# Turning the rows of the first feed-forward pass by transposing transfers instead of on TensorE

## The chip, the cores and the metric

The kernel runs on one core of one Trainium2 chip. The metric is device time in microseconds of one execution. One execution was also profiled; all positions in the trace (such as 672.4 us) are microseconds from the start of that execution's span.

## The reference

The input `x` is 8 batches of 512 rows of 512 numbers. The model is one layer: `x = x + attention(layernorm(x), ctx)` with 16 heads and a band mask, and then `x = x + ffn(layernorm(x))`. The feed-forward part, which is where the change lies, works on quantised values:

```python
def quant_linear(x, w, b):              # applied twice: w1 is 2048 x 512, w2 is 512 x 2048
    xq, s_in = quant_act_uint8(x)       # one scale for the whole of x: max(x) / 255, rounded, clipped
    wq, s_w = quant_weight_int8_perchannel(w)
    bq = quant_bias_int32(b, s_in, s_w)
    return jnp.einsum('btd,fd->btf', xq, wq) + bq

h = relu(quant_linear(layernorm(x), w1, b1))
x = x + quant_linear(h, w2, b2)
```

The scale of the second product's input is the maximum over all of `h`, so the first product of all batches has to be finished before the second can begin.

## The kernel before, in words

The kernel has three stages. Attention over the 8 batches runs to about 663 us of the trace. The first feed-forward pass (672.4 to 793.8 us) multiplies the rounded rows by `w1`. The second pass rounds the hidden values and multiplies them by `w2` until the end.

The first pass goes through 8 batches (`for n in range(B)`), and in each through 16 feature tiles f (FT = 16) of 128 features. For a tile, TensorE makes 4 products (k = 0 to 3, each 128 features by 512 rows, bf16) into one of four PSUM banks, f % 4, in `first_product` (L921 to L932). VectorE takes each bank, adding zero and keeping the maximum of each feature, and writes it as float32 to SBUF (L1460): 6 of 16 tiles of a batch stay in SBUF (`kept`), 10 go into `ring` buffers, from where SP stores them to DRAM, one transfer for each quarter q of a batch (L531, 512 or 768 KB). TensorE may be 4 tiles ahead of VectorE at most (`acc1_taken`).

TensorE needs the rows of a batch with the model dimension on the partitions. The rows lie in SBUF the other way round, so each tile of 128 rows by 512 numbers has to be turned, in four blocks of 128 x 128. During batch n the rows of batch n + 1 are made ready, one row tile q in each quarter of the pass (4 feature tiles):

1. SP has loaded the float32 rows of that tile from DRAM (`load_x1`, L474, 256 KB), two batches ahead.
2. VectorE normalises and rounds them to uint8 (`x_round`, L1427). This stands in VectorE's order ahead of its taking of tile f = 4q, and behind its taking of tile 4q - 1.
3. ScalarE casts them to bf16 into `xqb[:, q]` (`to_bf16`, L1040).
4. TensorE turns the four blocks into PSUM by products with the identity (`turn_x`, `turn_tile`, L825). This stands behind tile f = 4q + 2.
5. ScalarE places the turned tile from PSUM in `xqT` (`x_place`, L1055). `xqT` has two halves, and batch n reads half n % 2.

TensorE begins batch n + 1 when all four row tiles of it are placed (`x_placed`). In the first three batches (n = 0, 1, 2), TensorE also turns one tile of `w2` in each quarter, behind f = 4q + 3 (L825 too), and ScalarE rounds, casts and places it (L1107, L1112, L1117). After batch 4 VectorE rounds the biases `b1` (L1469 to L1483) before it goes on. Batch 0's own rows are turned by TensorE ahead of the pass.

SP's program is one queue in the order in which it is written. In the pass it is, for each batch n and quarter q: the load of row tile q of batch n + 2, once `x_round` for batch n + 1 has freed its place; then the store of quarter q of batch n, once VectorE has taken tile 4q + 3. ScalarE issues no transfer in this stage, and GpSimd has nothing to do in it.

Of the kernel before, what the change touches and what calls it, by code (L numbers as in the profile page):

```python
# [31 lines left out]
P = 128  # L32
# [33 lines left out]
def build(nc, x, ctx_in, wq, bq, wk, bk, wv, bv, wo, bo, w1, b1, w2, b2, out):  # L66
    B, S, D = x.shape
    F = w1.shape[0]
    DK = D // HEADS
    KT = D // P  # L70
    HG = P // DK
    TT = S // P
    FT = F // P
# [80 lines left out]
    def number(kinds, b, use):  # L154

        return len([1 for _, (kind, _) in ring_uses[:ring_number[b, use]] if kind[0] in kinds])

    BEFORE_GROUPS = count(before_loop, GROUPS)
    BEFORE_OTHERS = count(before_loop, OTHERS)
    ALL_OTHERS = len([1 for _, (kind, _) in ring_uses if kind[0] in OTHERS])  # L160

    def ring_place(b, use):
# [3 lines left out]
    with ExitStack() as stack:  # L166
        def sem(name):
            return stack.enter_context(nc.semaphore(name))
# [5 lines left out]
        def sb(name, shape, dt, where=None):  # L174
            size = (math.prod(shape[1:]) * BYTES[dt] + 31) // 32 * 32
            here = at[0] if where is None else where
            if where is None:
                at[0] += size
            return nc.alloc_sbuf_tensor_at(name, shape, dt, offset=here)
# [89 lines left out]
        xq8 = sb("xq8", [P, TT, D], U8)  # L269
        xqb = sb("xqb", [P, TT, D], BF16)  # L270
# [11 lines left out]
        QT = FT // 4  # L282
# [10 lines left out]
        xqT = sb("xqT", [P, KT, 2 * S], BF16, xqT_at)  # L293
# [31 lines left out]
        def x_bank(number):  # L325

            return (banks_67 + banks_45)[number] if number < TT else banks_67[number % 2]
# [65 lines left out]
        x_int8, x_bf16, x_turned, x_placed = (sem(f"x_{n}") for n in ("int8", "bf16", "turned", "placed"))  # L393
# [4 lines left out]
        acc1_ready = sem("acc1_ready")  # L398
        acc1_taken = sem("acc1_taken")
        zero_ready = sem("zero_ready")  # L400
        wide_ready, row_turned = sem("wide_ready"), sem("row_turned")
        rows_ready = sem("rows_ready")
        h_out = [sem(f"h_out{q}") for q in range(QT)]
        h_back = [[sem(f"h_back{g}_{q}") for q in range(QT)] for g in range(2)]
        h8_ready = sem("h8_ready")
# [13 lines left out]
        def _(sp):  # L419
# [53 lines left out]
            def load_x1(i, t):  # L473
                sp.dma_start(x1_in[:, t, :], x1_dram[bass.ds(i * TT + t, 1), :, :].rearrange("n p d -> p (n d)")  # L474
                             ).then_inc(x1_back[t], 16)
# [49 lines left out]
            for n in range(B - 1):  # L525
                for q in range(QT):
                    if n + 2 < B:
                        sp.wait_ge(x_int8, (n + 1) * TT + (q + 1))
                        load_x1(n + 2, q)
                    sp.wait_ge(acc1_taken, n * FT + (4 * q + 4))  # L530
                    sp.dma_start(h_dram[n, q, :, 0:GROUP[q], :], ring[q][:, :, :]).then_inc(h_out[q], 16)  # L531

# [152 lines left out]
        def _(pe):  # L685
# [17 lines left out]
            def cut(i, n=P):  # L703
                return slice(i * n, (i + 1) * n)
# [117 lines left out]
            def turn_tile(src, place, bank, number, widened, turned):  # L822
                pe.wait_ge(widened, number + 1)
                for k in range(4):
                    tr = pe.transpose(bank.bitcast(BF16)[:, cut(k)], src[:, place, cut(k)], ident_b[:, :])  # L825
                tr.then_inc(turned, 1)

            def turn_x(number):

                if number >= TT:  # L830
                    pe.wait_ge(x_placed, number - 1)
                turn_tile(xqb, number % TT, x_bank(number), number, x_bf16, x_turned)

            def turn_w2(number):
                if number >= 2:
                    pe.wait_ge(w2_placed, number - 1)
                turn_tile(wb, number % 2, banks_45[number % 2], number, w2_bf16, w2_turned)
# [77 lines left out]
            for t in range(TT):  # L915
                turn_x(t)
                if t % 2 == 1:
                    idle_products(3, banks[:, 0, :], w1T)

            def first_product(n):  # L920
                pe.wait_ge(x_placed, n * TT + TT)  # L921
                for f in range(FT):

                    if n * FT + f >= 4:
                        pe.wait_ge(acc1_taken, n * FT + (f - 3))
                    for k in range(KT):
                        mm = pe.matmul(banks[:, f % 4, :], w1T[:, k, cut(f)], xqT[:, k, cut(n % 2, S)],  # L927
                                       start=(k == 0), stop=(k == KT - 1))
                    mm.then_inc(acc1_ready, 1)
                    if f % 4 == 2 and n < B - 1:  # L930
                        turn_x(n * TT + (TT + f // 4))
                    if f % 4 == 3 and W2_AHEAD + n * FT // 4 < W2_PARTS:  # L932
                        turn_w2(W2_AHEAD + n * FT // 4 + f // 4)

            for n in range(B):
                first_product(n)
# [38 lines left out]
        def _(act):  # L975
# [60 lines left out]
            def to_bf16(dst, src, number, ring, rounded, widened, turned):  # L1036
                act.wait_ge(rounded, number + 1)
                if number >= ring:
                    act.wait_ge(turned, number + 1 - ring)
                act.copy(dst[:, number % ring, :], src[:, number % ring, :]).then_inc(widened, 1)  # L1040
# [12 lines left out]
            def x_place(i, t):  # L1053
                act.wait_ge(x_turned, i * TT + (t + 1))
                act.copy(xqT[:, :, i % 2 * S + t * P:i % 2 * S + (t + 1) * P],  # L1055
                         x_bank(i * TT + t).bitcast(BF16)[:, 0:4 * P].rearrange("p (k n) -> p k n", k=4)
                         ).then_inc(x_placed, 1)
# [46 lines left out]
            def w2_round(n):  # L1104

                m, g = divmod(n, FT // 4)
                own.link(act, act.activation(w8[:, n % 2, :], w2_nat[:, m, g * 512:(g + 1) * 512], ACT.Identity,  # L1107
                                             scale=inv_w2[:, m:m + 1]))

                if n >= 2:  # L1110
                    act.wait_ge(w2_turned, n - 1)
                act.copy(wb[:, n % 2, :], w8[:, n % 2, :]).then_inc(w2_bf16, 1)  # L1112

            def w2_place(n):
                m, g = divmod(n, FT // 4)
                act.wait_ge(w2_turned, n + 1)
                act.copy(w2T[:, 4 * g:4 * g + 4, m * P:(m + 1) * P],  # L1117
                         banks_45[n % 2].bitcast(BF16)[:, 0:4 * P].rearrange("p (k n) -> p k n", k=4)
                         ).then_inc(w2_placed, 1)
# [12 lines left out]
            def first_pass(n):  # L1132

                for t in range(TT):
                    part = W2_AHEAD + n * FT // 4 + t
                    if n < B - 1:
                        to_bf16(xqb, xq8, n * TT + (TT + t), TT, x_int8, x_bf16, x_turned)
                    if part < W2_PARTS:
                        w2_round(part)
                    if n < B - 1:  # L1140
                        x_place(n + 1, t)
                    if part < W2_PARTS:
                        w2_place(part)

            for n in range(B):
                first_pass(n)
# [440 lines left out]
```

## Time and profile before

| | |
|---|---|
| Median of 3 runs | 917.61 us (917.1 to 918.65) |
| The profiled execution's own time | 918.19 us |
| Its span, first to last instruction | 916.4 us |
| Busy: PE, VectorE, ScalarE, GpSimd | 877.0, 728.3, 560.1, 434.4 us |
| Mean granted TensorE clock | 0.995 |
| Moved by DMA over the span | 114.00 MB, mean 124 GB/s |

Busy time is an average over stages of different kinds, so a change in one stage has to be read from that stage's stretch. "PE" is TensorE's products, "PEld" its weight loads, which overlap them; DVE is VectorE, ACT is ScalarE, POOL is GpSimd, SPq and ACTq are the queues from which SyncE and ScalarE issue transfers. A product's duration in the rows is longer than the pace at which products follow each other, because they are pipelined; the chain of waits shows the pace.

### The profile page before, as it was taken

The numbers are of one execution on the slowest core, as the hardware profiler recorded it, in microseconds if no ns is written. First come the engines' busy times: TensorE is split into PE (matmuls) and PEld (weight loads), VectorE is DVE, ScalarE is ACT, GpSimd is POOL, SyncE is SP. The second block draws the span as 40 slices with busy tenths as digits, with TensorE's granted clock in tenths as the row PEclk, the third lists the DMA queues.
The fourth block names the chain that finished last, engine by engine and source line by source line (L and its number), as shares of the span: only waits on it lengthen the run. The fifth ranks groups of instructions, "written<-read, shape, count | busy, mean of one in ns | idle before, by whom it ended". The sixth has DMA issues, their size and how long they took to land.

```text
span 916.4 us, 19585 instructions
## 1 busy us (share of the span) xinstructions
PE 877.0 (96%) x6860; PEld 596.4 (65%) x6860; DVE 728.3 (79%) x2225; ACT 560.1 (61%) x1703; POOL 434.4 (47%) x485
## 2 busy tenths in 40 slices
PE   7899999999999999999999999998999999999997
PEld 7677767777777777776777777775755544444443
DVE  5667678878778888887987887876678888788898
ACT  4556656665565656656665665766567533299983
POOL 2447755874875677586577668655600000000001
PEclk9999999999999999999999999999999999999999
DMA  9500210130222212032032021006356666779973
GB/s 305 178 1 2 93 59 24 59 139 24 71 92 70 70 64 88 25 104 93 24 117 93 14 68 62 13 25 232 103 167 236 241 222 224 253 253 334 348 273 115
DMA packets 49425, 114.00 MB, mean 124 GB/s; under 512 B 8112, under 2 KB 8112, under 8 KB 48304
## 3 DMA queue, kind: packets, MB, share of 16 engines
q1 hardware_dynamic: 48272, 112.75, 35.5%
q8 instruction: 55, 0.90, 0.4%
q14 instruction: 42, 0.34, 0.1%
q10 hardware_dynamic: 1056, 0.00, 0.1%
HBM read 77.61 MB, written 35.13 MB: 123 GB/s over the span
## 4 chain that ended last, share of the span: by engine, by line
PE 59%; DVE 22%; issue 10%; ACT 7%; DMA 1%; POOL 1%; SPq 0%; ACTq 0%; DVEq 0%
PE banks L694 19%; PE banks L927 12%; PE banks L959 11%; PE banks L799 5%; ACT probs L1019 4%; PE banks L788 4%; PE banks L818 4%; DVE neg_max L1279 3%; DVE banks L1266 3%; PE banks L735 3%; DVE pT L1288 2%; DVE banks L1274 2%; DVE res_stats L1253 1%; DMA c_nat<-in_ctx 1%; PE banks L825 1%
## 5 line engine op out<-in xcount | busy, mean ns | idle before, releaser
L626 POOL TENSOR_TENSOR pT<-pT,sides_T 128x512 f32<-128x512 f32 x128 | 165.5, 1293 | 127.5 <-ACT pT L1029 126.1
L1019 ACT ACTIVATE probs<-banks,neg_max 128x128 f32<-128x128 f32 x512 | 181.3, 371 | 38.5 <-DVE neg_max L1279 35.9
L635 POOL TENSOR_TENSOR probs<-probs,recip 128x512 f32<-128x512 f32 x128 | 134.2, 1058 | 68.6 <-DVE recip L1284 68.0
L1266 DVE COPY_PREDICATED banks<-below,banks 128x256 f32<-128x256 int32 x256 | 96.7, 423 | 73.8 <-issue 73.3
L1029 ACT COPY pT<-banks 128x512 f32<-128x512 f32 x128 | 75.1, 587 | 111.3 <-PE banks L799 111.3
L927 PE MATMUL banks<-xqT,w1T 128*128 128x512 bf16 x512 | 117.2, 379 | 0.0
L959 PE MATMUL banks<-w2T,hq 128*128 128x512 bf16 x492 | 106.7, 379 | 1.9 <-DVE hq L1519 1.9
L1019 ACT ACTIVATION_READ_ACCUMULATOR probs<-banks,neg_max 128x1 f32 x512 | 107.4, 210 | 0.0
L1279 DVE TENSOR_REDUCE neg_max<-banks 128x2 f32<-128x256 f32 x256 | 95.8, 416 | 0.0
L818 PE MATMUL banks<-pT,v 128*32 128x128 f32 x2048 | 82.9, 279 | 12.6 <-DVE pT L1288 11.5
L1288 DVE TENSOR_TENSOR pT<-banks,sides_T 128x512 f32<-128x512 f32 x128 | 87.1, 680 | 4.3 <-ACT pT L1029 4.0
L959 PEld LDWEIGHTS banks<-w2T,hq 128*128 128x128 bf16 x492 | 48.0, 98 | 60.2 <-DVE hq L1519 1.5
L818 PEld LDWEIGHTS banks<-pT,v 128*32 128x32 f32 x2048 | 48.4, 109 | 55.2 <-issue 37.3
L799 PE MATMUL banks<-ident,probs 128*128 128x128 f32 x512 | 83.9, 286 | 0.4 <-POOL probs L635 0.3
L927 PEld LDWEIGHTS banks<-xqT,w1T 128*128 128x128 bf16 x512 | 48.1, 98 | 51.4 <-ACT xqT L1055 1.2
L788 PE MATMUL banks<-k_group,q_group 32*128 32x256 f32 x1024 | 73.3, 400 | 3.6 <-ACT q_group L1007 3.6
L799 PEld LDWEIGHTS banks<-ident,probs 128*128 128x128 f32 x512 | 53.6, 140 | 34.8 <-issue 26.0
L977 ACT ACTIVATE aT_hi<-banks 128x128 fp32r<-128x128 f32 x128 | 35.7, 279 | 52.0 <-PE banks L818 51.6
L1460 DVE CUSTOM_DVE_ANT_0 ring<-banks,zero 128x512 f32<-128x512 f32 x80 | 55.3, 692 | 10.6 <-PE banks L927 10.3
L675 POOL PARTITION_ALL_REDUCE sc<-sc x1 | 0.4, 351 | 128.4 <-DVE sc L1492 128.4
L788 PEld LDWEIGHTS banks<-k_group,q_group 32*128 32x128 f32 x1024 | 46.3, 184 | 19.1 <-issue 10.2
L680 POOL TENSOR_TENSOR x_res<-x_res,b_row 128x512 f32<-128x512 f32 x2 | 4.5, 2276 | 110.2 <-DVE hq L1519 110.2
(179 smaller groups left out, 2003.7 us busy)
## 6 DMA issues: line engine op xcount, KB each, us to landing
h_groups<-ring SPq DMA_DIRECT2D x14, 768.0 KB, 3.8
c_nat<-in_ctx SPq DMA_DIRECT2D x8, 1024.0 KB, 7.4
x_rows<-res SPq DMA_DIRECT2D x32, 256.0 KB, 2.0
x_in<-x_rows SPq DMA_DIRECT2D x32, 256.0 KB, 4.0
x_res<-x_rows SPq DMA_DIRECT2D x32, 256.0 KB, 4.8
h_groups<-ring SPq DMA_DIRECT2D x14, 512.0 KB, 2.9
x_nat<-in_x SPq DMA_DIRECT2D x8, 768.0 KB, 4.9
res<-in_x SPq DMA_DIRECT2D x24, 256.0 KB, 3.7
```

Of the source, the lines that this page charges most:

```text
L626: pool.tensor_tensor(pT[:, 2, :].rearrange("p (h q) -> p h q", h=HG), pT[:, 0, :].rearrange("p (h q) -> p h q", h=HG), sides_T[:, 1, :].un ...
L635: pool.tensor_tensor(probs[:, r, :, :], probs[:, r, :, :], recip[:, r, :].unsqueeze(2).to_broadcast([P, HG, P]), ALU.mult).then_inc(probs_ ...
L694: mm = pe.matmul(bank, a, c, start=(n == 0), stop=(n == 3 * len(steps) - 1))
L788: mm = pe.matmul(o, q_group[rows, c % 2, cut(j + n)], k, start=True, stop=True, tile_position=(h * DK, 0))
L799: tr = pe.transpose(turn_bank[:, cut(h)], probs[:, u % 4, h, :], ident[:, :])
L818: mm = pe.matmul(value_bank[h * DK:(h + 1) * DK, :], vN[:, parity, t, first:first + DK], pT[:, 1 + i, cut(h)], start=(i == 0), stop=(i == ...
L927: mm = pe.matmul(banks[:, f % 4, :], w1T[:, k, cut(f)], xqT[:, k, cut(n % 2, S)], start=(k == 0), stop=(k == KT - 1))
L959: mm = pe.matmul(sum_bank(k, t), hq[:, (k * FT + f) % HQ, cut(t)], w2T[:, f, :], start=(f == 0), stop=(f == FT - 1))
L1019: last = act.activation(probs[:, r, h, :], score_bank[h][:, n * 2 * P:n * 2 * P + P], ACT.Exp, scale=-1.0, bias=neg_max[:, r, h:h + 1], ac ...
L1266: last = dve.copy_predicated(four[:, :, 0, :], below[:, :].bitcast(I32).unsqueeze(1).to_broadcast([P, 2, P]), four[:, :, 1, :])
L1279: dve.tensor_reduce(neg_max[:, r:r + 2, h], four[:, :, 0, :], AX.X, ALU.min).then_inc(max_ready, 1)
L1288: dve.tensor_tensor(pT[:, 1, :].rearrange("p (h q) -> p h q", h=HG), turn_bank.rearrange("p (h q) -> p h q", h=HG), sides_T[:, 0, :].unsqu ...
```

## The change

The rows of batch 0 are turned as before. For batches 1 to 7, steps 4 and 5 above are replaced: SP issues four transposing transfers for each row tile, one for each block of 128 x 128 bf16 (32 KB), from `xqb` directly to `xqT`, both in SBUF. They stand in SP's order between the load and the store of the same quarter. They wait for ScalarE's cast of the tile and for the end of the products of batch n - 1, which read the same half of `xqT`. Each row tile has a semaphore `x_over[q]`; TensorE waits for all four at the start of each batch from 1 on, and ScalarE's cast waits for `x_over[t]` of the batch before, since the transfer reads `xqb`.

```diff
+        x_over = [sem(f"x_over{q}") for q in range(QT)]
...
@@ SP
                     if n + 2 < B:
                         sp.wait_ge(x_int8, (n + 1) * TT + (q + 1))
                         load_x1(n + 2, q)
+
+                    sp.wait_ge(x_bf16, (n + 1) * TT + (q + 1))
+                    sp.wait_ge(acc1_ready, max(n * FT, 1))
+                    for k in range(KT):
+                        sp.dma_start(xqT[:, k, (n + 1) % 2 * S + q * P:(n + 1) % 2 * S + (q + 1) * P],
+                                     xqb[:, q, k * P:(k + 1) * P], transpose=True).then_inc(x_over[q], 16)
                     sp.wait_ge(acc1_taken, n * FT + (4 * q + 4))
                     sp.dma_start(h_dram[n, q, :, 0:GROUP[q], :], ring[q][:, :, :]).then_inc(h_out[q], 16)
@@ TensorE
             def turn_x(number):
-                if number >= TT:
-                    pe.wait_ge(x_placed, number - 1)
                 turn_tile(xqb, number % TT, x_bank(number), number, x_bf16, x_turned)
...
             def first_product(n):
-                pe.wait_ge(x_placed, n * TT + TT)
+                if n == 0:
+                    pe.wait_ge(x_placed, TT)
+                else:
+                    for q in range(TT):
+                        pe.wait_ge(x_over[q], 16 * KT * n)
...
-                    if f % 4 == 2 and n < B - 1:
-                        turn_x(n * TT + (TT + f // 4))
@@ ScalarE
                     if n < B - 1:
-                        to_bf16(xqb, xq8, n * TT + (TT + t), TT, x_int8, x_bf16, x_turned)
+                        act.wait_ge(x_int8, n * TT + (TT + t) + 1)
+                        if n > 0:
+                            act.wait_ge(x_over[t], 16 * KT * n)
+                        else:
+                            act.wait_ge(x_turned, t + 1)
+                        act.copy(xqb[:, t, :], xq8[:, t, :]).then_inc(x_bf16, 1)
                     if part < W2_PARTS:
                         w2_round(part)
-                    if n < B - 1:
-                        x_place(n + 1, t)
```

## Rows read from the trace of the kernel before

**Rows 1.** Busy time by stretch: us, then each engine's busy time, granted clock, DMA share, GB/s.

```profile
672.30:793.80 121.50, 119.74 (x675) 58.86 (x675) 102.32 (x325) 55.06 (x92) 0.00 (x0) 1.00 0.65 228
```

**Rows 2.** Groups by line, 672.3 to 793.8 us: busy us, mean ns | idle before, its releaser.

```profile
L927 PE MATMUL banks<-xqT,w1T 128*128 128x512 bf16 x512 | 117.2, 379 | 0.0
L1040 ACT CAST xqb<-xq 128x512 bf16<-128x512 uint8 x28 | 17.3, 617 | 30.1 <-DVE xq L1427 30.1
L1055 ACT COPY xqT<-banks 128x512 bf16<-128x512 bf16 x28 | 16.4, 585 | 16.4 <-PE banks L825 16.4
L825 PE MATMUL banks<-ident_b,xqb 128*128 128x128 bf16 x112 | 10.8, 219 | 1.8 <-ACT xqb L1040 1.8
```

**Rows 3.** The chain that ended last, pieces in order: start, us, what.

```profile
672.40 2.63 PE banks L927 x12
675.03 0.22 PE banks L825 x4
675.26 0.86 PE banks L927 x4
676.12 0.22 PE banks L825 x4
...
764.20 0.22 PE banks L825 x4
764.42 3.45 PE banks L927 x16
...
779.13 13.83 PE banks L927 x64
```

**Rows 4.** ScalarE's timeline: start, us, instruction, idle before it; casts of row tiles.

```profile
677.35 0.62 ACT L1040 CAST xqb<-xq 128x512 bf16<-128x512 uint8 x1 [0.38 <-DVE xq L1427]
685.15 0.62 ACT L1040 CAST xqb<-xq 128x512 bf16<-128x512 uint8 x1 [0.39 <-DVE xq L1427]
...
770.19 0.62 ACT L1040 CAST xqb<-xq 128x512 bf16<-128x512 uint8 x1 [1.47 <-DVE xq L1427]
777.55 0.62 ACT L1040 CAST xqb<-xq 128x512 bf16<-128x512 uint8 x1 [1.47 <-DVE xq L1427]
```

**Rows 5.** Timelines of SP's and ScalarE's queues: start, us of issuing, the transfer.

```profile
0.78 0.48 ACTq L1061 DMA_DIRECT2D bk_c<-in_L_xattn_bk  x1
1.30 0.58 ACTq L1061 DMA_DIRECT2D bq_c<-in_L_xattn_bq  x1
...
655.33 0.43 SPq L515 DMA_DIRECT2D b_c<-in_L_ffn_b  x1
655.81 1.37 SPq L516 DMA_DIRECT2D b_c<-in_L_ffn_b  x1
...
734.72 0.32 SPq L531 DMA_DIRECT2D h_groups<-ring  x1
746.21 0.34 SPq L474 DMA_DIRECT2D x_in<-x_rows  x1
```

**Rows 6.** Transfers by kind: count, KB each, median us from issue to landing.

```profile
x_rows<-res SPq DMA_DIRECT2D x32, 256.0 KB, 2.0
x_nat<-in_x SPq DMA_DIRECT2D x16, 128.0 KB, 2.7
b_c<-in_L_ffn_b SPq DMA_DIRECT2D x1, 8.0 KB, 3.2
...
h_groups<-ring SPq DMA_DIRECT2D x14, 768.0 KB, 3.8
x_in<-x_rows SPq DMA_DIRECT2D x24, 256.0 KB, 3.8
```

**Rows 7.** Timeline around VectorE's rounding of the biases, after batch 4.

```profile
751.66 0.55 DVE L1427 TENSOR_SCALAR xq<-x_in,x_mean_var,n_a 128x512 uint8<-128x512 f32 x1
753.01 0.38 PE L825 MATMUL banks<-ident_b,xqb 128*128 128x128 bf16 x4 [1.76 <-ACT xqb L1040]
```

**Rows 8.** TensorE's timeline before and at two long gaps.

```profile
8.75 2.40 PE L850 MATMUL banks<-ident 128*128 128x128 f32 x20
13.82 3.35 PE L735 MATMUL banks<-ident,c_nat 128*128 128x128 f32 x16 [2.67 <-DMA c_nat<-in_ctx]
...
905.94 4.48 PE L969 MATMUL banks<-w2T,hq 128*128 128x512 bf16 x20
```

**Rows 9.** Busy time by stretch, columns as in the first group; the seventh figure is the clock.

```profile
13.00:14.00 1.00, 0.18 (x1) 0.19 (x2) 0.92 (x7) 0.00 (x0) 0.00 (x0) 0.64 1.07 393
14.00:15.00 1.00, 1.00 (x6) 1.00 (x6) 0.17 (x1) 0.03 (x1) 0.00 (x0) 0.50 1.04 383
16.00:17.00 1.00, 1.00 (x7) 1.00 (x7) 0.91 (x2) 0.74 (x2) 0.00 (x0) 0.66 1.05 387
...
912.00:914.00 2.00, 0.00 (x0) 0.00 (x0) 1.87 (x3) 0.00 (x0) 0.00 (x0) 1.00 0.61 239
```

## The prediction

> **What bounds the kernel now.** I read the page first for the stages, then the busy time of the stretch that the change touches, then its groups by line, the chain of waits through it, and the timelines of ScalarE and SP beside it. In the first pass TensorE is busy 119.74 of 121.50 us and VectorE 102.32 [rows 1]. The chain says the same: it lies on L927 and L825, one piece behind the other. A turned tile (4 instructions) costs 0.22 us of the chain, at either of the two places where tiles are turned, and products follow at 13.83 / 64 = 0.216 us [rows 3], though a turning instruction is listed with 219 ns and a product with 379 [rows 2]. So the pass is TensorE's pace, and the price of a turn is its share of the chain.
>
> **When the rows of the next batch are ready.** Call B the start of a batch's products. B of batch 6 is 764.42 + 4 x 0.216 = 765.28, since the piece of 16 products begins with tile 15 of batch 5; B of batch 0 is 672.40 [rows 3]. The last cast of batch 6 ends at 777.55 + 0.62 = 778.17, so 12.89 us behind B; that of batch 0 ends at 685.77, 13.37 behind B. The second cast of a batch ends 5.53 behind B (770.81) and 5.57 (677.97) [rows 4]. Today the last turn (behind f = 14) follows the last cast within a tile, and TensorE goes on.
>
> **What goes.** 28 row tiles (112 instructions) are turned in the pass [rows 2], 28 x 0.224 = 6.3 us of the chain (the chain prints 0.22; its starts, 675.03 to 675.26, give the third digit). ScalarE's 28 placings, 16.4 us, go too, but ScalarE is busy 55.06 of 121.50 us [rows 1, 2], with 30.1 us idle before the casts alone, and the casts are released by VectorE's rounding: worth nothing on the path. The cast's new wait, for transfers of a batch before, is met long before. Once, after batch 4, VectorE is held by the biases; the first rounding comes at 751.66 and TensorE idles 1.76 us before the turn that waits for it [rows 7]. That wait goes as well: TensorE may then fill four banks, and any stall at the batch's start lies beside VectorE's block. Take 1.8. Together -8.1 us.
>
> **What comes.** Per quarter SP issues 4 transfers more, 112 in all. No row shows a transposing transfer, so both its prices are bounded.
>
> Issue, per transfer: plain ones in this pass take 0.32 and 0.34 us, the least in the trace; those cut into single elements take 0.43, 1.37, 0.48 and 0.58, mean 0.72 [rows 5]. A transposition handles two-byte elements, so I take the mean of these four, 0.72, and keep 0.32 and 1.37 as ends.
>
> Landing, from the issue of the last one: 2.0 us for a 256 KB store, 2.7 for a 128 KB load, 3.2 for a transfer by elements, and 3.8 for the loads of this pass, which lie behind the stores [rows 6]. The block is small, and the store and the load ahead of it are issued about 3 us before the last transposing one. I take 2.7, with ends 2.0 and 3.8.
>
> The Trainium skill (Advanced Engine Details and Errata, section X-Bar Transpose (TRN2)) says that transposing transfers are as fast as ordinary ones, at 350 to 400 GB/s. By it the 128 KB of a row tile would take some 0.4 us as an estimate, and landing would stay near its least. The Trainium skill (DMA: Bandwidth & Descriptors, section Rules for kernel authors) speaks against the change: below 64 KB one pays mostly overhead. No row of this trace has a transposing transfer to test either.
>
> **The sum.** Two paths lead to the last landing of a batch, both with 0.05 us from cast to SP (SP's load at 746.21 follows a rounding as quickly).
>
> Path 1, the last cast. Without three earlier turns (3 x 0.224) it ends at B + 12.22 in a late batch (n = 3 to 6) and B + 12.70 in an early one (n = 0 to 2). Then 0.05, three issues of 0.72 and 2.7 for the fourth: B + 17.13 and B + 17.61.
>
> Path 2, SP itself. A quarter of TensorE's pace is 16 products, 3.45 us. SP has 4 x 0.72 + 0.32 + 0.34 = 3.54 to issue, so it falls slightly behind. From the second cast (B + 5.31 late, B + 5.35 early, one turn less): 0.05 + 2.88 + 0.66 + 2.88 + 0.66 + 2.16 + 2.7 = 11.99, so B + 17.30 and B + 17.34.
>
> TensorE has done its 64 products at B + 13.83, and in an early batch also four turned tiles of w2, B + 14.73. The stall at the start of the next batch is therefore 17.30 - 13.83 = 3.47 us, four times, and 17.61 - 14.73 = 2.88, three times: +22.5 us. It repeats, as the next casts are tied to TensorE through VectorE's takings. The edges of the pass don't move otherwise: batch 0's rows are turned as before, and after batch 7 everything shifts as one.
>
> +22.5 - 8.1 = +14.4. The profiled execution took 918.19 us (span 916.4 and 1.8 around it): 932.6. The median of the runs is 0.6 below it, so 932.0.
>
> At the low ends (0.32, 2.0): path 1 gives B + 15.23 and B + 15.71, stalls 1.40 and 0.98, +8.5 - 8.1 = +0.4, so 918.0. At the high end of issue (1.37, 2.7): path 2 is 9.38 + 11 x 1.37 = B + 24.45, stalls 10.6 and 9.8, +71.8 - 8.1 = +63.7, so 981.3. With 3.8 for landing in place of 2.7, 7.7 more than the forecast: 940.
>
> **The rivals.**
>
> *SP's issuing is the bound.* Beyond about 0.7 us per transfer each further 0.1 us costs 11 x 0.1 per batch, 7.7 us in all. At 1.0 us: 954; at 1.37: 981. For it: the one row at 1.37, and that SP has only 3.45 us a quarter. Against: three of the four rows by elements are below 0.6. The same would come from the rings if a transfer were cut so finely that the 0.65 share [rows 1] went past 1. 27%.
>
> *No stall, faster.* The block never leaves SBUF; if four transfers were issued and landed in TensorE's 13.83 - 12.27 = 1.56 us behind the last cast, nothing would stall. Only the turns would be gone, and half of the 1.8 (TensorE then waits for banks instead): 917.6 - 7.2 = 910.4. With a for issue and L for landing, it decides at 3a + L of about 2.7 us (7 stalls of 1.1 us eat the 8.1). For: memory on the chip at both ends. Against: no transfer of the trace lands in under 2.0 us [rows 6]. 9%.
>
> *Break-even.* The low ends, 918.0; 7%.
>
> *The clock falls in the stalls.* With a gap of 2.67 us listed before 13.82, the clock stands at 0.64, then 0.50 until about 16.3 [rows 8, 9]: level 1.2 GHz in place of 2.4, for 2.5 us after TensorE resumed, so 1.25 us lost. After the last product (910.4) it was still 1.00 to 914 [rows 8, 9], a longer gap than my stalls, so I don't charge it. If it came each time: 7 x 1.25 = 8.8, so 941. 9%.
>
> **How the numbers follow.** Forecast as worked out, stall at every batch's start, 921 to 950: 48%, predicted 932. The rivals as above. Low end of the range: 916, just below break-even, leaving most of the faster case out. High end: 982, the row at 1.37. Faster by over 0.2% (about what a measurement of this kernel can tell from no change): 9%. Within 0.2%: 7%. Slower: 84%, the sum of the rest.
>
> **What would show it.** Right: in the profile of the changed kernel, idle time before L927 (its weight loads) released by transfers into xqT, seven times, about 3 us each, and chain pieces of DMA xqT there; a batch lasting about 17.4 us in place of 14.7 and 15.6; L825 with xqb only 16 times; SP's row of a transposing transfer near 0.7 us with landing near 2.7; VectorE busy as long as before with more idle before L1460. Wrong: no such idle time (faster); a SP timeline without a gap and a landing of the first tiles late too (issue or rings as bound, then h_out or the loads may come late as well); clock below 1.00 in the pass. If one transfer lands in well under 1 us, or takes well over 1.4 us to issue, the forecast fails on that term.

## The result and the profile after

The changed kernel takes 1003.62 us in the median of 4 runs (1001.77 to 1006.0); the kernel before, measured again beside it, 918.13 us. The ratio is 1.0925, with a 95% interval of 1.0906 to 1.0945. The profiled execution took 1001.77 us, span 1000.0, against a span of 916.4 before: 83.6 us more.

The first pass alone accounts for it. This is the busy time of its stretch in the changed kernel (length, PE, PEld, DVE, ACT, POOL, granted clock, DMA share, GB/s), to be set beside [rows 1]:

```profile
672.30:877.60 205.30, 128.57 (x564) 56.28 (x564) 103.15 (x326) 39.21 (x64) 0.00 (x0) 0.83 0.49 153
```

The stretch is 83.8 us longer, the DMA share has fallen from 0.65 to 0.49, and VectorE does the same 102 to 103 us of work. So no engine and no ring is full; something in a queue is. The groups by line of the changed kernel (L936 was L927, L1150 is the cast that was at L1040) and the transposing transfer's own rows name it (x112: least, median and longest ns of issuing):

```profile
L936 PE MATMUL banks<-xqT,w1T 128*128 128x512 bf16 x512 | 127.2, 412 | 76.7 <-DMA xqT<-xqb 76.7
L1150 ACT CAST xqb<-xq 128x512 bf16<-128x512 uint8 x28 | 17.3, 617 | 101.0 <-DVE xq L1438 101.0
...
L535 SPq DMA_TRANSPOSE xqT<-xqb x112: 1094/1232/1812, 673.5 to 858.1; - x112
DMA to landing us min/median/max: 2.2/2.4/5.1
```

TensorE waits 76.7 us for transfers into `xqT`, in seven stalls, where [rows 2] had none. SP needs 1.23 us to issue one. TensorE's timeline shows the stalls (the number in brackets is the idle time before the row) and SP's queue shows batch 3 between two of them:

```profile
699.38 5.14 PE L936 MATMUL banks<-xqT,w1T 128*128 128x512 bf16 x16 [12.25 <-DMA xqT<-xqb]
726.36 5.30 PE L936 MATMUL banks<-xqT,w1T 128*128 128x512 bf16 x16 [10.59 <-DMA xqT<-xqb]
753.18 15.90 PE L936 MATMUL banks<-xqT,w1T 128*128 128x512 bf16 x64 [10.27 <-DMA xqT<-xqb]
780.54 15.87 PE L936 MATMUL banks<-xqT,w1T 128*128 128x512 bf16 x64 [11.46 <-DMA xqT<-xqb]
```

```profile
753.03 5.47 SPq L535 DMA_TRANSPOSE xqT<-xqb  x4
759.48 0.32 SPq L538 DMA_DIRECT2D h_groups<-ring  x1
759.94 0.54 SPq L475 DMA_DIRECT2D x_in<-x_rows  x1
760.59 5.63 SPq L535 DMA_TRANSPOSE xqT<-xqb  x4
766.27 0.58 SPq L538 DMA_DIRECT2D h_groups<-ring  x1
766.89 0.44 SPq L475 DMA_DIRECT2D x_in<-x_rows  x1
767.43 5.23 SPq L535 DMA_TRANSPOSE xqT<-xqb  x4
772.71 0.58 SPq L538 DMA_DIRECT2D h_groups<-ring  x1
773.33 0.43 SPq L475 DMA_DIRECT2D x_in<-x_rows  x1
773.86 5.34 SPq L535 DMA_TRANSPOSE xqT<-xqb  x4
```

From 760.59 on SP has no gap. A batch takes 780.54 - 753.18 = 27.36 us, where it took 14.7 before. The granted clock (seventh figure) falls within each stall and stays low into the next batch, as the stretches of the changed kernel show:

```profile
770.00:780.50 10.50, 0.00 (x0) 0.00 (x0) 0.28 (x1) 0.62 (x1) 0.00 (x0) 0.70 0.43 130
780.60:783.80 3.20, 3.20 (x8) 1.07 (x9) 0.70 (x2) 0.00 (x0) 0.00 (x0) 0.50 0.73 228
...
758.50:767.00 8.50, 8.50 (x42) 3.85 (x40) 7.80 (x26) 1.38 (x3) 0.00 (x0) 1.00 0.44 144
```

0.50 is the 1.2 GHz level. A batch's 64 products take 15.9 us on TensorE instead of the 13.97 that the experiments below show at full clock.

The account: 76.7 us of stalls, 14.0 of low clock (each group of products behind a stall against the same group at full clock, 3.61 us for 16 and 13.97 for 64: 1.53, 1.69, 1.93, 1.90, 2.03, 2.15, 2.78), less 6.3 for 28 turned tiles and 1.8 for the wait at the biases, is 82.6, against 83.6 of span. The rest is about what seven stalls leave out, as each is counted from the end of a product that is listed with 0.38 us while products follow at 0.22: 7 x 0.16 = 1.1, an estimate.

### The profile page after: what moved, and what is told of

Same layout as the page of the kernel before. It is cut to its first block, busy times and chain, and to the rows that moved or that the text cites. A ratio compares the mean times of both kernels' runs of the same rounds, so it can differ in the third digit from the quotient of the medians.

```text
span 1000.0 us, 19452 instructions
## 1 busy us (share of the span) xinstructions
PE 887.2 (89%) x6748; PEld 595.0 (59%) x6748; DVE 728.6 (73%) x2225; ACT 544.4 (54%) x1675; POOL 434.7 (43%) x485
## 4 chain that ended last, share of the span: by engine, by line
PE 53%; DVE 20%; issue 10%; SPq 7%; ACT 6%; DMA 3%; POOL 1%; ACTq 0%; DVEq 0%
PE banks L701 18%; PE banks L936 10%; PE banks L966 10%; SPq L535 6%; PE banks L806 4%; ACT probs L1026 4%; PE banks L795 4%; PE banks L825 4%; DVE neg_max L1290 3%; DVE banks L1277 3%; PE banks L742 3%; DVE pT L1299 2%; DMA xqT<-xqb 2%; DVE banks L1285 1%; DVE res_stats L1264 1%
## 5 line engine op out<-in xcount | busy, mean ns | idle before, releaser
L936 PE MATMUL banks<-xqT,w1T 128*128 128x512 bf16 x512 | 127.2, 412 | 76.7 <-DMA xqT<-xqb 76.7
L936 PEld LDWEIGHTS banks<-xqT,w1T 128*128 128x128 bf16 x512 | 52.6, 105 | 146.4 <-issue 95.2
L1471 DVE CUSTOM_DVE_ANT_0 kept<-banks,zero 128x512 f32<-128x512 f32 x48 | 32.9, 689 | 73.2 <-PE banks L936 73.2
L1150 ACT CAST xqb<-xq 128x512 bf16<-128x512 uint8 x28 | 17.3, 617 | 101.0 <-DVE xq L1438 101.0
```

## The experiments

Each run is the changed kernel with the one difference that is named; in the runs by row tile, the tiles left out are handled as in the kernel before. The diffs are shortened to the lines that matter. One caution on the changed kernel's chain of waits: at 712.61 it goes from VectorE's rounding over a cast to SP (713.73), though SP was issuing without a gap from 706.39 on. The step is an inferred releaser, and SP's timeline is the better witness of a full queue.

**One transfer for a row tile, and two.** The destination's block dimension takes several blocks of 128 columns.

```diff
-for k in range(KT):
-    sp.dma_start(xqT[:, k, rows], xqb[:, q, k * P:(k + 1) * P], transpose=True)
+for k in range(0, KT, 4):          # 2 in the run with pairs
+    sp.dma_start(xqT[:, k:k + 4, rows], xqb[:, q, k * P:(k + 4) * P], transpose=True)
```

> The changed kernel with one transposing transfer for each row tile of 128 x 512 in place of four of 128 x 128: 28 in the pass instead of 112, the same bytes. Theory 1, issue costs by the transfer: 1.2 to 1.6 us each, SP has some 2.3 us to issue per quarter and is no bound; only the last cast's path is left, landing at about B + 12.3 + 2.6 = 14.9 in a late batch, so stalls of about 1 us and 912 to 920 us. Theory 2, issue costs by the bytes or by pieces of a fixed size: 4.9 us each, the queue is as full as before and the time stays at 995 to 1005.

> The changed kernel with two transposing transfers of 128 x 256 for each row tile. Theory 1 (by the transfer): 1.2 to 1.6 us each, landing of a tile one issue later than with one transfer, so stalls near 2.2 us and 920 to 928 us. Theory 2 (by size): 2.5 us each, 995 to 1005 us. A mixed law, a + b per block, shows as a value between, and with the one-transfer run gives both a and b.

Measured: one transfer 932.46 us (926.6 to 937.09; ratio 1.014, interval 1.0102 to 1.0178); pairs 947.03 us in one run. Issue and landing of the transfer, first with one, then with pairs:

```profile
L535 SPq DMA_TRANSPOSE xqT<-xqb x28: 1189/1376/2188, 675.1 to 795.6; - x28
DMA to landing us min/median/max: 2.4/4.0/5.1
```

```profile
L535 SPq DMA_TRANSPOSE xqT<-xqb x56: 1179/1242/1936, 672.7 to 804.7; - x56
DMA to landing us min/median/max: 2.3/3.2/5.0
```

The medians for blocks of 32, 64 and 128 KB are close, 1.23, 1.24 and 1.38 us: issue is paid by the transfer. 71 of the 85 us are gone with the count. But the times are above what theory 1 gave. What is left in the run with one transfer is seven stalls of 1.63 to 3.08 us, and a clock that falls behind some:

```profile
710.92 3.61 PE L936 MATMUL banks<-xqT,w1T 128*128 128x512 bf16 x16 [2.73 <-DMA xqT<-xqb]
728.01 13.97 PE L936 MATMUL banks<-xqT,w1T 128*128 128x512 bf16 x64 [2.22 <-DMA xqT<-xqb]
761.85 16.87 PE L936 MATMUL banks<-xqT,w1T 128*128 128x512 bf16 x64 [3.08 <-DMA xqT<-xqb]
781.59 15.55 PE L936 MATMUL banks<-xqT,w1T 128*128 128x512 bf16 x64 [2.87 <-DMA xqT<-xqb]
```

**Plain copies of the same blocks.**

```diff
-    xqb[:, q, k * P:(k + 1) * P], transpose=True)
+    xqb[:, q, k * P:(k + 1) * P])
```

> The changed kernel with its 112 transfers as plain copies of the same 32 KB blocks from xqb to xqT, so the rows arrive unturned and the output is not the reference's. Theory 1, the transposing form is what is dear: issue near 0.32 us, landing near 2.0, so stalls near 1.0 to 1.4 us and 916 to 921 us. Theory 2, 112 small transfers are dear in any form: issue near 1.2 us and 990 to 1005 us.

Measured: 948.46 us in one run. The transfer's rows in that kernel:

```profile
L535 SPq DMA_DIRECT2D xqT<-xqb x112: 464/612/993, 671.3 to 806.7; - x112
DMA to landing us min/median/max: 1.8/2.5/3.9
```

Between the theories: a plain copy of this shape costs 0.61 us to issue, not 0.32, and the transposing form twice that. The run is also a test of my sum, since 0.61 is close to the 0.72 that I had assumed. The stalls are 3.59, 4.02, 3.25, 3.98, 3.98, 4.47 and 2.71, together 26.0, where the sum gave 22.5 at 0.72 and would give 19.5 at 0.61. The low clock behind them costs 13.6 more (such as 5.30 for the first 16 products instead of 3.61). I had charged nothing for the clock.

The same kernel shows what the neighbours cost in a full queue. Behind copies without a gap a store takes 0.59 us and a load 0.43; after a wait of SP the store takes 0.33:

```profile
675.56 2.62 SPq L535 DMA_DIRECT2D xqT<-xqb  x4
678.23 0.59 SPq L538 DMA_DIRECT2D h_groups<-ring  x1
694.60 0.33 SPq L538 DMA_DIRECT2D h_groups<-ring  x1
```

These are the prices that they have in the changed kernel too (0.58 and 0.43), so it is not the transposing form that makes them dearer.

**Idle products in the stalls.**

```diff
+    idle_products(45, banks[:, 6, :], w1T)     # n > 0, ahead of the waits
     for q in range(TT):
         pe.wait_ge(x_over[q], 16 * KT * n)
```

> The changed kernel with 45 products that nobody reads (into bank 6) at the start of each batch from 1 on, ahead of the waits for the transfers; they fill some 9.7 us of the 10 to 12 us stall. Theory 1, the low clock behind a stall lies on the path, because SP's second group waits for the first quarter's products: the first 16 products take 3.45 us instead of 5.1 to 5.3, and each batch gets 1.7 us shorter, so 988 to 992 us. Theory 2, SP's queue alone sets the period: clock at 1.00, but 999 to 1004 us as before.

Measured: 1001.71 us in one run, mean clock 0.989 instead of 0.959. The products held the clock in four of the seven batches, those from 728.12, 782.64, 809.22 and 863.40. The outcome is theory 2's. Two of the held batches in a row, and the start of the next, in which the clock fell again:

```profile
782.64 13.97 PE L937 MATMUL banks<-xqT,w1T 128*128 128x512 bf16 x64 [1.80 <-DMA xqT<-xqb]
809.22 13.97 PE L937 MATMUL banks<-xqT,w1T 128*128 128x512 bf16 x64 [2.89 <-DMA xqT<-xqb]
836.18 16.87 PE L937 MATMUL banks<-xqT,w1T 128*128 128x512 bf16 x64 [3.28 <-DMA xqT<-xqb]
```

These two lasted 26.6 and 27.0 us, against 27.1 and 27.1 for the same batches of the changed kernel; the held batch from 728.12 lasted 27.3 against 26.8. So at most 0.5 us came back, where theory 1 gave 1.7. SP issued without a gap from 782.48 to 809.06, 26.6 us for one batch. That is the floor (4 x (5.3 + 1.2) = 26 by the sum), and the low clock mostly lies beside it.

**Loads and stores moved to GpSimd, without and with idle products.**

```diff
-    load_x1(n + 2, q)                                  # SP
-    sp.dma_start(h_dram[...], ring[q][:, :, :])
+    pool.dma_start(x1_in[:, q, :], ...)                # GpSimd, same waits
+    pool.dma_start(h_dram[...], ring[q][:, :, :])
+    idle_products(40, banks[:, 6, :], w1T)             # TensorE, second run only
```

> The changed kernel with the pass's loads (from batch 2 on) and stores issued by GpSimd instead of SP; SP issues only the 112 transposing transfers. Theory 1, the period of a batch is the sum of what SP issues (16 x 1.27 + 4 x 0.3 + 8 stores and loads at 0.6 with their gaps = 26 us): without stores and loads it falls to about 22 us, so 7 x 4.5 = 30 us less, 965 to 975 us. Theory 2, the transposing transfers themselves, not the queue in front of them, set the pace: 995 to 1005 us.

> The kernel with loads and stores issued by GpSimd and SP left with the 112 transposing transfers, and in addition 40 products that nobody reads at the start of each batch. Theory 1, with SP's queue no longer full its second group waits for the first quarter's products and the cast behind them, so the low clock now lies on the path: the first 16 products take 3.45 us in place of 5.3 or more, and each of 7 batches gets 1.5 to 2 us shorter: 983 to 988 us. Theory 2, the clock is beside the path here too: 995 to 1000 us.

Measured: 997.59 and 981.48 us, one run each. The first missed theory 1's range by more than 20 us. What SP waited for in its transposing line, first without, then with idle products (total, times, longest):

```profile
SPq L532 <- ACT xqb L1153: 26.6, 12, 4.5
```

```profile
SPq L532 <- ACT xqb L1154: 11.2, 11, 1.7
```

The time freed in SP's queue came back as a wait for casts, which hang on the products after the stall, and these ran at 1.2 GHz. VectorE waited for no load in either run. With the clock held in every batch, 16 us went. So, by one run of each, the clock is beside the path where SP's queue is full and on it where it is not. Batches of the second run still lasted 24.1 to 24.7 us: from 672.5 to 841.7 SP did nothing but issue the 112 transfers and wait 11.2 us, so one cost it 1.41 us, and sixteen 22.6.

**Which row tiles go by transfers.** Tiles outside the set are turned by TensorE and placed by ScalarE as in the kernel before.

```diff
+BY_DMA = (3,)            # or (0, 1), or (0, 1, 2) with one transfer each
+if q in BY_DMA: ...      # SP's waits and transfers
+if f % 4 == 2 and n < B - 1 and f // 4 not in BY_DMA: turn_x(n + 1, f // 4)
```

> Only the last row tile of each batch goes by four transposing transfers, tiles 0 to 2 by TensorE and ScalarE as before. SP's queue is far from full (4 x 1.3 us a batch). Theory 1 (the path from the last cast): landing at B + 12.9 + 0.05 + 4.1 + 2.35 = 19.4, TensorE done at B + 14.5, a stall of 4.9 us (4.4 in the early batches), with 1.5 less for the turns and 1.8 for the biases: 946 to 950 us, and up to 12 us more if the clock falls behind each stall. Theory 2, only the full queue stalls: 914 to 920 us.

Measured: 961.12 us in one run, within theory 1 if the falling clock is counted, which fell behind all seven stalls. The path from the last cast exists by itself, with stalls of 4.3 to 5.4 us where 4.4 and 4.9 had been worked out. The rows put them down to "issue"; that they end with the transfers is seen on SP, which issued the last one at 754.1, and this landed about 2.3 us later, just ahead of the first row:

```profile
756.54 4.44 PE L944 MATMUL banks<-xqT,w1T 128*128 128x512 bf16 x12 [4.74 <-issue]
777.62 4.28 PE L944 MATMUL banks<-xqT,w1T 128*128 128x512 bf16 x12 [4.75 <-issue]
```

> Only the first two row tiles of each batch go by (four) transposing transfers; tiles 2 and 3 are turned by TensorE and placed by ScalarE as before. SP has 8 x 1.3 us of them and 8 stores and loads in a batch of some 14.3 us, and they are wanted only at the next batch's start. Theory 1, what costs is SP's full queue and the late last tile: no stall is left, 14 turned tiles fewer, 14 x 0.224 = 3.1 us, so 914 to 916 us. Theory 2, a transposing transfer also holds up the loads and stores on the same rings enough to make VectorE wait: 918 to 930 us.

Measured: 929.34 us, ratio 1.0119 (1.0105 to 1.0133), so my theory 1 missed. The time is in theory 2's range, but VectorE waited for no load; TensorE waited for the transfers, 10.1 us in six stalls. Half the transfers, none of them for a late tile, and still a loss. SP's timeline of that kernel:

```profile
743.49 6.02 SPq L542 DMA_TRANSPOSE xqT<-xqb  x4
749.55 0.58 SPq L545 DMA_DIRECT2D h_groups<-ring  x1
750.18 0.43 SPq L481 DMA_DIRECT2D x_in<-x_rows  x1
750.72 5.35 SPq L542 DMA_TRANSPOSE xqT<-xqb  x4
756.11 0.58 SPq L545 DMA_DIRECT2D h_groups<-ring  x1
756.73 0.43 SPq L481 DMA_DIRECT2D x_in<-x_rows  x1
757.21 0.79 SPq L545 DMA_DIRECT2D h_groups<-ring  x1
758.04 0.49 SPq L481 DMA_DIRECT2D x_in<-x_rows  x1
758.58 1.43 SPq L545 DMA_DIRECT2D h_groups<-ring  x1
760.06 0.48 SPq L481 DMA_DIRECT2D x_in<-x_rows  x1
760.64 5.87 SPq L542 DMA_TRANSPOSE xqT<-xqb  x4
```

A batch's issues take 760.64 - 743.49 = 17.15 us without a wait, more than the 14.3 of TensorE's pace. I had counted 0.32 and 0.34 for the store and the load; in this queue without gaps they take 0.43 to 1.43.

> Row tiles 0, 1 and 2 of each batch go by one transposing transfer of 128 x 512 each, tile 3 by TensorE and ScalarE as before. Theory 1: the stall of the kernel with one transfer per tile comes from the last tile alone; without it nothing stalls and 21 turned tiles fewer give 4.7 us: 912 to 914 us. Theory 2, the third tile lands too late as well, or the rings hold up what VectorE and TensorE need: 917 us or more.

Measured: 911.7 us (911.57 to 912.7), ratio 0.9927 with an interval of 0.9914 to 0.9941: 0.7% faster than the kernel before. The stretch of the pass in that kernel:

```profile
672.30:788.00 115.70, 114.34 (x580) 54.16 (x590) 101.63 (x326) 43.16 (x71) 0.00 (x0) 1.00 0.85 262
```

It is 5.8 us shorter than [rows 1]: 21 x 0.224 = 4.7 for the turned tiles and 1.0 because the wait at the biases [rows 7] shrank to 0.78. TensorE waits for no transfer there. The DMA share rose from 0.65 to 0.85, so the rings have less room left than before.

**Transposing transfer first, and idle products, each on the kernel with one transfer for a row tile.**

```diff
 for q in range(QT):
-    load(q); transpose(q); store(q)
+    transpose(q); store(q - 1); load(q)
```

> From the kernel with one transposing transfer per row tile: in SP's order each transposing transfer now stands ahead of the store of the quarter before and of the load, which follow it. Theory 1, the landing of 4.0 us there is made by the 768 KB store and the 256 KB load issued 1 to 2 us ahead of it on the same rings: landing falls to 2.4 to 3.0 us, the stalls from 2.2 to 3.1 down to 0.9 to 1.6 us, and the clock falls less often: 915 to 923 us. Theory 2, a transposing transfer of 128 KB takes 4 us by itself: 927 to 937 us as before.

> The kernel with one transposing transfer per row tile, with 9 products that nobody reads at the start of each batch, in 1.9 of the 2.2 to 3.1 us of stall. Theory 1, its spread of 926.6 to 937.1 us is the clock falling behind some of the stalls (1.6 to 2.9 us each time) and not behind others: with the products it never falls, 924 to 928 us, and the runs lie within 2 us of each other. Theory 2, the spread is of the transfers' landing: 927 to 937 us, as wide as before.

Measured: order 920.06 us (918.72 to 922.75), ratio 1.002 (1.0006 to 1.0033), as theory 1 has it: landing from 4.0 to 2.9 us in the median, stalls 0.81 to 2.15 (theory 1 had at most 1.6), clock full in every batch. So a good part of the landing was the store and the load ahead on the same rings. The idle products gave 929.65 us (927.52 to 931.35), ratio 1.0122 (1.01 to 1.0145), above the 924 to 928 of theory 1. In its profile the clock did not fall in the pass (batches of 16.8 to 17.1 us), and the runs lie closer together than before (3.8 us against 10.5), but the interval overlaps that of the kernel without them.

The mean clocks of the single runs say more on the spread. In the kernel without idle products, 937.09, 933.39, 931.52 and 926.6 us went with 0.985, 0.989, 0.991 and 0.996. Time at 1.2 GHz lowers the mean clock by half its share of the span, and where it lies on TensorE's path half of it is lost; so 0.011 of 935 us is 10.3 us, an estimate, for a spread of 10.5. With idle products the same holds (0.996 to 0.991, 4.6 us for 3.8), and at 0.996 they were no faster (927.52 and 928.6 against 926.6). So the spread goes with the clock, and the products gave nothing at equal clock.

## Why the prediction was wrong, step by step

- **The direction and the places held.** TensorE stalls at the start of each of the seven batches for the transfers into `xqT`; VectorE's work is unchanged.
- **The price of the turns held.** 0.224 us of the chain per tile gives the kernel with 21 tiles moved within 0.1 us. ScalarE's placings were indeed worth nothing.
- **The price of issuing failed.** I took 0.72 us, the mean of four transfers by elements [rows 5]; it is 1.23 in the median, and 1.36 on average over the eleven that count (14.96 us from 760.59 on, without the stores and loads between), as the first of a group takes 1.4 to 1.8. That alone is 7.0 of the 10.1 us by which a batch's last landing was missed (B + 27.4 for B + 17.3), seven times over. The upper end that I had kept, 1.37, was the right one, yet the forecast stood at 0.72.
- **The neighbours' price failed.** Path 2 used 0.66 for a store and a load. Issued without a gap behind other transfers, plain or transposing, they take 1.2 with their gaps, twice on the path: 1.1 us more.
- **Path 2 began too late.** It starts at the second cast and leaves out that SP must first issue tile 0's four transfers, from B - 0.15. With dearer issues that is the floor: some 26 us for everything SP issues in a batch, 26.6 where it was seen without a gap. The path with measured prices at full clock would be 5.31 + 17.37 + 2.58 = 25.3, a little under it. In the run, 7.39 (end of the cast) + 0.02 + 17.37 (SP) + 2.58 (landing, and TensorE's start) = 27.36 us behind B.
- **The clock failed.** I charged nothing, because after the last product it had stood at 1.00 for longer than my stalls [rows 8, 9]. The other gap in those rows, 2.67 us with a fall, was the better witness: the clock fell in each of the seven stalls. It was also read too short. A mean of 0.66 from 16 to 17 puts the return at about 16.7, not 16.3, so 2.9 us at 1.2 GHz and 1.4 lost each time; measured were 1.5 to 2.8. The second cast ended 2.1 us late (B + 7.39 for B + 5.31) behind the slow products; in a batch with the clock held it ended at B + 5.46. In the changed kernel little of this is won back by holding the clock, as the queue is the floor; it was 13.6 us with plain copies and 16 with loads and stores on GpSimd.
- **Landing held** for the four small ones, 2.4 us for 2.7.

The failed step, then, is the price of issuing in path 2: 0.72 us where 1.36 was measured. The rival "SP's issuing is the bound" is what happened, with the sign that the prediction names for it, a SP timeline without a gap; at its row of 1.37 us it gave 981 us. Its distance of 22 us is about seven times the two terms that it left out, 1.1 for the neighbours and 2.1 for the cast behind slow products, an estimate from batch 3. The range ended at that rival without the clock and without a dearer neighbour: costs that come together with it were priced each alone or not at all.

The Trainium skill (Advanced Engine Details and Errata, section X-Bar Transpose (TRN2)) calls these transfers as fast as ordinary ones, at 350 to 400 GB/s. In the rings the first half holds here against plain copies of the same blocks, the second does not. The queue's lines (packets, MB, share of 16 engines) before, with transposing transfers (span 1000.0 us) and with plain copies (span 946.7):

```profile
q1 hardware_dynamic: 48272, 112.75, 35.5%
q1 hardware_dynamic: 66192, 116.43, 34.7%
q1 hardware_dynamic: 64400, 116.43, 37.0%
```

Share times span is 325, 347 and 350 us: the same 3.68 MB took some 22 us of all rings transposed and 25 us as copies, an estimate, so about 170 GB/s and not more, where all transfers of the kernel before moved at 347. But the rings were busy for only 0.49 of the changed kernel's pass; what decided was SP's time to issue, 1.23 against 0.61 us. The Trainium skill (DMA: Bandwidth & Descriptors, section Rules for kernel authors) says that below 64 KB one pays mostly overhead. The runs agree: four times the bytes in one transfer raised its issue from 1.23 to 1.38 us.

## What to carry to other kernels

When transfers are added to a queue, first add up everything that queue issues in one period, with the neighbours, and compare it with the period; only then follow the path from the last producer. A form of transfer that the trace does not show has an unknown price per transfer, so count transfers, and merge them until the count no longer matters. Leave the tile that is ready last on the engine with the shortest delay, and move only those that have time to land.

## What the runs showed of the hardware

- A transposing transfer from SBUF to SBUF costs SP 1.23 us to issue at 128 x 128, 1.24 at 128 x 256 and 1.21 to 1.40 at 128 x 512 in bf16 (medians of four kernels); a plain copy of 128 x 128 costs 0.61, and this pass's stores 0.32 [rows 5].
- A plain store issued without a gap behind other transfers, transposing or plain, takes 0.58 us instead of 0.32, and a load 0.43 instead of 0.34. Single ones took 1.4 to 2.1, and a load of the kernel before took 1.45 too.
- With loads and stores gone from SP's queue, the transposing transfers' landing was not shorter but longer, 3.0 against 2.4 us in the median, though the last one of a batch still landed in 2.3. Whether the rings or the other queue's transfers make that is open.
- Whether the clock fell in a stall of 2 to 3 us was not settled by its length. With two transfers for a row tile it stayed full over 3.14 us and had fallen after 2.65 (64 products take 13.97 us at full clock):

```profile
730.06 13.97 PE L936 MATMUL banks<-xqT,w1T 128*128 128x512 bf16 x64 [3.14 <-DMA xqT<-xqb]
807.32 15.39 PE L936 MATMUL banks<-xqT,w1T 128*128 128x512 bf16 x64 [2.65 <-DMA xqT<-xqb]
```
